# Products of a block of ones on TensorE at the end of the first attention and at the start of three later blocks

### Which function is being tuned?

```python
x = x + _L0_xattn_ref(_layernorm(x), ctx_1024, ctx_1024, mask, Wq, bq, ...)   # 16 heads of 8, causal, softmax
x = x + _L0_ffn_ref(_layernorm(x), Wr, br, W1, b1, W2, b2)                    # top 2 of 16 experts, 128 -> 256 -> 128, gelu
x = x + _L1_xattn_ref(_layernorm(x), ctx_1024, mask, Wq, Wkv, Wo)             # 2 heads of 64
x = x + _L1_ffn_ref(_layernorm(x), up, gate, down, router, w_up_s, ...)       # top 1 of 8 experts, silu(gate)*up, plus a shared expert
```

### Which lines change?

A helper multiplies the block of ones with itself (128 rows, 512 columns, bf16) n times into a bank of PSUM whose content isn't used, and stands at eight places in TensorE's order: 5 products in pass 31 of the first attention, 2 and 3 in pass 32, 6 at its end, 12 ahead of the first product of layer 0's expert block, 10 ahead of the router block's first transposes and 5 behind them, 24 ahead of the last expert block. The products wait for nothing. Nothing else is changed.

```diff
+def keep_clock(pe, R, bank, n):
+
+    for _ in range(n):
+        pe.matmul(bank.rearrange("p (a k) -> p a k", k=P), R.ones[:, :],
+                  R.ones[:, :].rearrange("p (a k) -> p a k", a=1).broadcast_to([P, 4, P]), start=True, stop=True)
...
                 if within(i + 1, NG):
                     proj_qv(i + 1, 1 - k)
+                if i == NG - 1:
+                    keep_clock(pe, R, ps_p[:, :], 5)
+                if i == NG:
+                    keep_clock(pe, R, ps_p[:, :], 2)
                 if routed:
                     pe.wait_ge(K.kept, r + 1)
...
                 if within(i, NG):
                     turn(i, 0)
+                if i == NG:
+                    keep_clock(pe, R, ps_p[:, :], 3)
                 if routed:
                     pe.wait_ge(both_ready, i)
...
             last.then_inc(table_ready, 1)
+            keep_clock(pe, R, ps_p[:, :], 6)
...
+            keep_clock(pe, R, ps_y[:, :], 10)
             turn(0)
+            keep_clock(pe, R, ps_y[:, :], 5)
             pe.wait_ge(K.ws_loaded, 2 * 16)
...
+            keep_clock(pe, R, ps_n[:, :, :].rearrange("p v k -> p (v k)"), 12)
             turn(0, 0, 0)
...
+            keep_clock(pe, R, ps_y[0][:, :], 24)
             turn(0, 0, 0)
```

### What does the profiler show before the change?

The page is one execution under the profiler, slowest core; times in us unless marked ns, Lnnn a source line. Parts: engine busy times, 40 slices in busy tenths (PEclk is TensorE's granted clock), DMA queues, the critical chain, the costliest instruction groups (busy, mean ns, idle before and its releaser), DMA issues. The chain is left out here.

```text
span 916.7 us, 27594 instructions
## 1 busy us (share of the span) xinstructions
PE 803.6 (88%) x9492; PEld 666.7 (73%) x9492; DVE 657.4 (72%) x2180; ACT 576.0 (63%) x1341; POOL 511.4 (56%) x626
## 2 busy tenths in 40 slices
PE   4999999999999889999971878878859999799996
PEld 2777777777777668999970555555538989689996
DVE  6699888888888746797443789999854676345554
ACT  4788889888898455666651777777746642133332
POOL 5043456565655677344347777777000666647777
PEclk9899999999999689999995899999978999989999
DMA  6110111121212845544432223233031224254431
GB/s 231 44 37 26 40 58 62 59 64 58 63 58 74 253 136 172 172 140 135 125 94 75 78 79 84 78 79 82 22 127 42 93 96 150 98 187 145 144 110 47
DMA packets 76069, 89.75 MB, mean 98 GB/s; under 512 B 23824, under 2 KB 60181, under 8 KB 75568
## 3 DMA queue, kind: packets, MB, share of 16 engines
q1 hardware_dynamic: 60544, 55.96, 20.4%
q0 software_dynamic: 14592, 32.01, 10.8%
q10 hardware_dynamic: 816, 0.26, 0.1%
HBM read 50.47 MB, written 34.03 MB: 92 GB/s over the span
## 5 line engine op out<-in xcount | busy, mean ns | idle before, releaser
L847 POOL DMA_INDIRECT a_got<-f_rows_out,f_pos_out x128 | 123.3, 963 | 41.6 <-issue 35.7
L1254 POOL DMA_INDIRECT f_rows_in<-f_xn_all,f_pos_i x96 | 93.8, 978 | 30.7 <-issue 25.6
L2045 POOL DMA_INDIRECT out<-f1e_y,f1e_ids x72 | 76.9, 1068 | 34.6 <-DVE f1e_y L2085 19.5
L1254 POOL DMA_INDIRECT f_rows_in<-f1r_xn_all,f_pos_i x60 | 57.6, 960 | 58.5 <-DVEq L1325 34.1
L1898 ACT ACTIVATE f0e_hT<-f0e_ps_h,f0e_w 128x256 f32<-128x256 f32 (+1 forms) x160 | 63.7, 449 | 37.8 <-PE f0e_ps_h L1956 37.6
L689 PE MATMUL a_ps_t<-ident,a_pr 128*128 128x128 f32 x512 | 77.3, 287 | 10.3 <-ACT a_both L626 6.0
L444 DVE TENSOR_REDUCE a_mx<-a_ps_s 128x16 f32<-128x1024 f32 x64 | 77.5, 1211 | 10.2 <-PE a_ps_s L676 10.2
L587 ACT ACTIVATE a_prT<-a_ps_t 128x512 f32<-128x512 f32 x128 | 69.5, 594 | 18.7 <-PE a_ps_t L689 18.7
L689 PEld LDWEIGHTS a_ps_t<-ident,a_pr 128*128 128x128 f32 x512 | 57.0, 144 | 32.5 <-ACT a_pr L580 19.2
L452 DVE TENSOR_TENSOR a_pr<-a_ps_s,a_mx 128x1024 f32<-128x1024 f32 x64 | 78.3, 1224 | 2.2
L1956 PE MATMUL f0e_ps_h<-f0e_xT,f0e_w 128*128 128x256 f32 (+1 forms) x320 | 77.5, 365 | 2.2 <-ACT f0e_xT L1866 1.2
(11 more groups left out here) (363 smaller groups left out, 2043.8 us busy)
## 6 DMA issues: line engine op xcount, KB each, us to landing
f1e_x<-f_rows_in SPq DMA_DIRECT2D x32, 272.0 KB, 2.7
f0e_x<-f_rows_in SPq DMA_DIRECT2D x64, 128.0 KB, 2.1
f_rows_out<-f0e_y SPq DMA_DIRECT2D x64, 128.0 KB, 2.0
f_w<-in_f_w SPq DMA_DIRECT2D x16, 257.0 KB
ctxT<-in_ctxT SPq DMA_DIRECT2D x32, 128.0 KB, 2.2
a_ctxT<-in_ctxT SPq DMA_DIRECT2D x32, 128.0 KB
a_kx<-a_kb SPq DMA_DIRECT2D x126, 32.0 KB
x_sb<-in_x SPq DMA_DIRECT2D x3, 1024.0 KB, 6.8
```

The source lines that it names most:

```text
L847: pool.indirect_dma_start(got[:, n, k, :], None, N.rows_out[:, :], bass.IndirectOffsetOnAxis(ap=N.pos_out[:, k, t:t + 1], axis=0)).then_in ...
L1254: pool.indirect_dma_start(N.rows_in, bass.IndirectOffsetOnAxis(ap=N.pos_i[:, k, t:t + 1], axis=0), self.row(t), None).then_inc(self.sent, 16)
L2045: pool.indirect_dma_start(rows_of_out, bass.IndirectOffsetOnAxis(ap=ids[:, n, u:u + 1], axis=0), y[:, n, u, :], None, bounds_check=B * S - ...
```

### How fast was the old version?

| what | value |
|---|---|
| median of 3 runs | 915.38 us (915.32 to 915.47) |
| the profiled execution: its own time / its span | 918.31 us / 916.7 us |
| TensorE busy / mean granted clock | 803.6 us (88%) / 0.951 |
| VectorE, ScalarE, GpSimd busy | 657.4, 576.0, 511.4 us |
| last product of the first attention ends / of the block before the last layer's router | 319.46 us / 675.65 us |
| GpSimd's last indirect send in the first attention: issued at, busy | 317.54 us, 0.95 us |
| first instruction after the meeting of the engines: expert block of layer 0, router block, last expert block | 320.67, 677.10, 798.23 us |
| last product of the router block ends | 796.52 us |

### What happened to the run time?

Run time stayed within half a per cent, down by 0.37%.

| | before | with the change |
|---|---|---|
| median | 915.42 us (6 runs, 915.12 to 916.91) | 911.98 us (6 runs, 911.42 to 913.75) |
| ratio | | 0.9963, 95% interval 0.9950 to 0.9976 |
| profiled execution: time / span | 918.31 / 916.7 us | 913.75 / 912.2 us |
| mean granted clock in it | 0.951 | 0.974 |

The kernel is faster by 3.4 us (interval 2.2 to 4.6). Both profiled executions are slower than their kernels' medians, that of before by 2.9 us, so the 4.5 us between the spans is more than the change gave.

A forecast was written before the change was run, and what follows sets the result against it. TensorE was taken to bound the three later blocks, each starting at the low clock after idleness. Gains of 1.1 + 2.4 + 1.0 = 4.5 us off 915.4 gave 910.9 us, range 908.2 to 914.0.

The forecast's parts named there:

- 1.1 (last block): Last expert block: 24 products end as the load lands; if the clock holds, a 3.6 us half-speed stretch shrinks, gaining 1.1 us.
- 2.4 (router block): Router block: ten products, then five behind the transposes, bring the clock back far sooner than 694.2; 2.4 us taken.
- 1.0 (experts of layer 0): Expert block of layer 0: 12 products bring the clock back before the first transposes; 2.0 saved less 0.9 lost, 1.0 us.
- 2.0 us saved by the clock: Layer 0's expert block: the clock, probably fallen in some 4 us of idleness, is back when the 12 products end.
- 0.9 us that the 12 products would delay the first transposes: Layer 0's expert block: the 12 products end near 325.5 instead of leaving the first transposes at 324.56, losing 0.9 us.
- The attention's end, nothing foreseen: End of layer 0's attention: TensorE's faster tail is lost, since GpSimd's last send at 317.54 and its landing hold the end.
- ScalarE's norms and table load would become the wait: Router block: halving 10 us of low-clock work would give 5, but ScalarE becomes the wait, so 2.4 us was taken.
- The strongest way to a slower kernel: All three blocks: the clock falls before the real products, which are delayed by 1, 1 and 2 us; about 917 us.

### Why was the prediction right in sign and size, and where it missed?

The prediction was 910.9 us, a gain of 4.5 us as the sum of 1.1 (last block), 2.4 (router block) and 1.0 (experts of layer 0); measured were 911.98 us and a gain of 3.4 us. That the sum came so close is in part luck: the change with the router block's 15 products left out gained 3.0 us (912.89 us against 915.88), where the other two terms foresaw 2.1, and the router block's own term of 2.4 was not seen.

**The main cause** is TensorE's granted clock at the starts of two blocks, layer 0's experts and the last experts. With all 67 added products in place but cut from 512 columns to 8, the gain was gone (915.88 us against 915.65, ratio 0.9997). With only the 24 ahead of the last block the kernel took 913.31 us, and with only those in the attention and ahead of layer 0's experts 913.52 us, both against 915.65. So the two places bring 2.3 and 2.1 us by the times, each by about 1.2 to 1.6 us either way; by the traces, the mean of the profiles with the products against that of the profiles without is 1.6 us in the last block (120.3 against 121.9) and 1.1 us in layer 0's experts (159.2 against 160.3).

**Last block, 1.1 us foreseen: right.** The 24 products were to end as the load lands and to keep the full clock. They took 5.34 us, ended 0.99 us ahead of the load, and the clock stayed at 2.4 GHz. The block was 1.0 us shorter in the pair of traces. Without them the clock came back 3.5 us after the first real product in the kernel before and 3.9, 5.4 and 5.8 us after it in three others, whose blocks took 121.5, 122.5 and 122.4 us against 121.3. So the mean gain is larger than the pair's.

**Layer 0's experts, 1.0 us foreseen: right in size, neither of its two terms.** The sum was 2.0 us saved by the clock, less 0.9 us that the 12 products would delay the first transposes. The clock was thought to have fallen in the pause after the attention. In the profiled run it never fell; in three other kernels with the same products it fell as the 12 began (granted clock 0.50 from 318 to 320 us in one of them), and there the 12 took 4.4 us and pushed the first transposes back by some 0.4 us, yet the clock was back before the block's real work. Block times of 158.8 to 159.4 us cover both. The loss was 0 to 0.4 us and not 0.9. The saving was smaller than 2.0 too: the first products of the experts' second layer started 7.1 to 7.4 us into the block with the 12 products and 8.3 to 8.9 us without them, 1.3 us apart in the mean. The two errors cancelled.

**The attention's end, nothing foreseen: right but for a half microsecond.** From the scores of the last pair to the next block it took 21.9 us in seven of the eight kernels, also with 8-column products and the clock low for part of it. GpSimd's sends end it: the last one ended at 318.5 us in the profiles of both kernels, and GpSimd then waited 2.4 us for its landing. Only the profile of before shows 22.4 (the wait is 2.9 us there). In it the clock had stayed low from 305 us on and TensorE's last product ended at 319.5 us, behind GpSimd's last send, which fits but was not tested by itself.

**Router block, 2.4 us foreseen: the step that failed.** The term was worked out from a low stretch that lasted from 682.0 to 694.3 us in the profile of before, 12 us (the prediction read 694.2). That length was no property of the kernel. In four other kernels without long products there, the clock was back 5.6 to 8.2 us after the first transposes, and the block took 116.3 us instead of 118.3. Against those the change's block, 117.2 us, is longer. The ten products ahead of the transposes were also sized at the full clock, to end 2.0 us into the block. The clock had fallen 0.8 us before they began; they took 4.43 us and ended 0.47 us ahead of the transposes. The prediction also said that ScalarE's norms and table load would become the wait, and they did; but it put nothing on a fall of the clock behind that wait. ScalarE's timeline in the kernel after:

```profile
683.67 1.28 ACT L1537 ACT_TABLE_LOAD   x1
...
684.96 0.60 ACT L1537 ACTIVATE f1r_hg<-f1r_ps_g 128x512 f32<-128x512 f32 x1
685.46 1.64 ACT L1519 ACTIVATE f1r_xn_all<-x_sb,away,rstd 128x128 f32<-128x128 f32 x4
```

The table load, the activation behind it and the norm end at 687.1 us. TensorE, fast now, had been done at 685.3; it waited 1.83 us, and then the clock fell and four gate products took 1.91 us instead of 1.03. With eight more products in that wait the fall was gone and the block took 115.4 us.

The transposes behind that wait, the third of the block, split its time in two. Their row in the kernel before, where they waited for nothing:

```profile
690.53 1.12 PE L1588 MATMUL f1r_ps_x<-ident,f1r_xn_all 128*128 128x128 f32 x4
```

They started 13.4 us into the block there, 13.3 us in the four other kernels without long products, and 12.4 to 12.5 us in the three with them. From their start to the block's end it took 103.0 us in the five kernels whose clock was full from there on, 104.7 us in the two whose clock fell again for 3.4 us, and 104.9 us in the kernel before, whose clock stayed low for 3.8 us more. So the long products gain 0.85 us ahead of ScalarE's wait, and the fall behind it costs 1.7. Of the low clock ahead of the wait only a part is felt: 8.2 us of it after the first transposes instead of 5.6 lengthened the block by 0.07 us. In place of the 2.4 us stand 0.85 us gained and 1.7 us lost, against the kernels whose clock returned after 5.6 to 8.2 us.

In whole-kernel times the router block's products alone were worth nothing (915.72 us against 915.65, ratio 0.9994 with an interval of 0.9979 to 1.0010); the change without them took 912.89 us, not less than the change's 911.98. Their mean worth as they stand is open, between a loss of about 0.9 us and a gain of about 1.1 by the traces.

The rest of the 4.5 us between the two profiled spans is not the change's doing. The second attention, whose code is the same, was 0.7 us shorter. In the profile of before the clock fell in it once more, at 510 us for 3.4 us, which it did in none of the seven other kernels; in all of those this block took 195.6 to 195.8 us, against 196.4 before. With 0.5 us at the attention's end, 1.2 of the 4.5 us is where the falls happened to stand.

The Trainium skill, page "TensorE: Matmul & The Clock Gate", section "What's actually happening", says that the window of the clock's monitor runs freely and isn't reset when a kernel starts, and that the transition therefore varies by 500 ns either way. The traces agree that it varies, but by far more: in five kernels without long products at the router block's start, the clock came back 5.6, 5.6, 5.7, 8.2 and 12.3 us after the first transposes. Here the measured spread of 6.7 us decides; no run shows how much of it the monitor alone makes.

The strongest way to a slower kernel, products at half speed in all three blocks that delay real ones by 4 us in all, did not come about. Products at half speed did occur in the router block and in some runs in layer 0's experts, and delayed a real product by some 0.4 us at most, as there was a wait to fill.

### What carries over to other kernels?

Where TensorE bounds a block and stands idle ahead of it in a wait that others set, products that fit into that wait can be worth a microsecond or two each, and nothing where the block goes on to wait for another engine: fill that wait too, or leave it. Size them to end before the real work is released. Don't take the length of a low-clock stretch from one profile: compare the same block in several, also those of other variants, before a term of a sum rests on it.

### What did the runs show of the hardware?

- The granted clock fell behind a short wait of TensorE: 0.4 to 0.6 us behind the end of a wait of 1.83 us in the router block of the change and of the kernel with the router's products alone. It did not fall about a wait of 1.05 us at the same place in the change without them. Ahead of the last block of the kernel before it fell 3.6 us into a wait of 6.9 us, at 800.1 us. After the attention, 2.9 us of idleness went by without a fall in the change, while with the attention's and layer 0's products alone the clock fell 0.3 us behind a pause of the same length.
- An added product of 512 bf16 columns took 0.22 us at the full clock (24 in 5.34 us) and 0.44 us at the low one (10 in 4.43 us), close to the 0.21 and twice that which the prediction worked out from a product of 128 columns.
- A stretch of 3.4 us at the low clock cost 1.7 us where TensorE was busy throughout (104.7 us against 103.0 for the rest of the router block). Ahead of the wait for ScalarE, where TensorE had time to spare, 2.6 us more at the low clock cost 0.07 us (blocks of 116.35 and 116.28 us).
